# Projecting k and v of the first three time units once, with their four-tap convolution on ScalarE and VectorE, in an AdaLN delta-rule block

## The chip, the cores and the metric

The kernel runs on one core of one Trainium2 chip. The metric is device time in microseconds (us) of one execution, as the median over several runs. The core has five instruction streams. TensorE does the matmuls, VectorE the elementwise work and the 32x32 transposes, and ScalarE the activations (and copies with a scale). GpSimd does small fills and copies, and SyncE issues most transfers. In the profile they are PE (with its weight loads as PEld), DVE, ACT, POOL and SP.

## The reference

The whole is one transformer block with adaptive layer norm, on 16 sequences of 512 tokens of width 128: attention of the delta-rule kind and then a mixture of 16 experts. Only the beginning of the attention matters here:

```python
def _causal_conv(x, w):                      # w: [128 channels, 4 taps]
    xp = jnp.pad(x, ((0, 0), (K - 1, 0), (0, 0)))
    return sum((xp[:, i:i + l, :] * w[:, i][None, None, :] for i in range(K)))

h = _layernorm(x, axis=-1) * (1 + ca) + sa
q_lin = silu(_causal_conv(h @ Wq, conv_q_w))
k_lin = silu(_causal_conv(h @ Wk, conv_k_w))
v_lin = silu(_causal_conv(h @ Wv, conv_v_w))
```

q, k and v of 8 heads of 16 then go through the chunkwise delta rule (chunks of 32 tokens, a state carried from chunk to chunk). There are also two FIR filters of v (3 and 31 taps), gates from a small network, norms, the output projection and the experts.

A causal convolution after a projection can be done in two ways. Either the projection is done once and the four taps are applied to its output (a shifted multiply and add for each tap). Or each tap is folded into the weights, and four matmuls with four shifted views of h are summed in PSUM.

## The kernel before

The kernel has four stages, each a block with its own streams and a barrier behind it: `stage_setup` (weights, modulation, the layer norm of the first 128 tokens of each sequence), `stage_front` (projections, delta rule), `stage_back` (gates, norms, output projection, router) and `stage_ffn` (experts). The change is in the first two.

**Layout.** A time unit t (0 to 15) is 32 tokens of all 16 sequences, 512 columns. The channels are the 128 partitions. `hT` holds the normalized h with three columns of the past ahead of it; `tokens(t, tap)` is the view of unit t shifted by a tap.

**The order in stage_front.** Each engine's stream is written out by hand as a loop over steps i from -6 to 15. In step i unit i+5 is projected (k, v, q, the gate network f0 and f1, then the `dense` group of small matmuls), unit i+4 gets its short FIR, its gates and its scaled k, unit i+3 its two triangular products (`gl`, `ga`), and unit i its step of the recurrence. From step -2 on VectorE also solves triangular systems (`solve`). So steps -5, -4 and -3, in which units 0, 1 and 2 are projected, hold the least work of the pipeline's fill.

**TensorE.** `project` (L735 to L745) does one kind in two halves of two taps, with other groups between the halves; each matmul shows as two records in the trace. The order in a step is: k first half, `sm` of the unit before (it needs the copy of `dense` in SBUF), `gl`, k second half, v first half, `ga`, v second half, four transposes of the layer norm's rows (`x`), q whole, f0 and f1, `dense`. All of these but `gl` and `ga` write two PSUM banks in turn, and `free_bank` waits until the last but one user of the bank has been emptied: v waits for k's activation (`silu_k`), q for v's (`v_raw`).

**ScalarE**, in a step: tanh for beta and the copy of the gates' logits (L594, L597, both behind VectorE's transpose of `sm`, L916), Silu of k (L607), its square (L611), normalized rows of x (L622), masked copies of q and of the scaled k of the unit before (L629, L632), Silu of v and its scaling by rho (L639, L641), the modulated h (L660), Silu and square of q (L677, L680), two Gelus (L684), the copy of `dense` (L701). In every second step there is also one Sqrt (L601).

**VectorE**, in a step: layer norm's shift (L896), the short FIR of the unit before (L902, L904, L906) and its transpose (L910), the transpose of `sm` (L916), of L (L920), the chain that scales k (L925 to L942), the mask of `ga` (L971), the transposes of k (L977) and v (L982), the layer norm statistics of x (L989, L992).

**GpSimd** does the inverse root of the layer norm (L557, L560) for the next rows, and the copies of the columns of the past (`v_halo` L546, `hT` L551).

**SyncE** loads all weights in `stage_setup` (L152); VectorE waits for all of them ahead of L317. In `stage_front` it loads the next rows of x after v of the step is transposed.

The wait that paces v, and that of q, are these:

```python
emptied = {"k": "silu_k", "v": "v_raw", ...}
def free_bank(pe, kind, n):
    if before[kind, n]:
        other, m = before[kind, n]
        need(pe, s[emptied[other]], m)
    return ps_p[bank[kind, n]]
```

Of the kernel before, what the change touches and what calls it, by code (L numbers as in the profile page):

```python
# [18 lines left out]
ALU = mybir.AluOpType  # L19
# [91 lines left out]
def stage_setup(nc, g, a):  # L111

    DRAWN = 3 + 3 * NQ + NB // 2 - 1
    with ExitStack() as stack:
# [7 lines left out]
        Wqkv = k.sb("Wqkv", [P, 3, D])  # L122
# [21 lines left out]
            + [(taps_row[:, n, :], w.rearrange("(u o) k -> u (o k)", u=1).broadcast_to([P, D * TAPS])) for n, w in enumerate(a.taps)] \  # L144
            + [(W2[:, :, :], a.fus_W2.rearrange("(m p) n -> p m n", p=P)), (floor_W[:, :], a.floor_W), (Wb[:, :], a.Wb)] + g.weights
# [245 lines left out]
def stage_front(nc, g, a):  # L391


    with ExitStack() as stack:
# [28 lines left out]
        attn = [k.sb(f"f_attn{u}", [P, NI, C]) for u in range(D_A)]  # L423
        r = k.sb("f_r", [P, W])
        u_wide, u_tok = k.sb("f_u_wide", [P, NB * 64]), k.sb("f_u_tok", [P, W])
# [11 lines left out]
                   state_ready r_ps r_ready u_ps u_ready u_copied s_ps o1_ps o_ps o_turned o_copied fir_ready y_ps y_kept gate_step shifted gates_exp q_root v_raw""".split()  # L437
# [37 lines left out]
        def free_bank(pe, kind, n):  # L475

            if before[kind, n]:
                other, m = before[kind, n]
                need(pe, s[emptied[other]], m)
            return ps_p[bank[kind, n]]  # L480

        def tokens(t, first):

            return hT[t // 4 % 2][:, :, t % 4 * C + first:t % 4 * C + first + C]

# [48 lines left out]
        @block.gpsimd  # L534
        def _(pool):
            pool.memset(state[1][:, :], 0.0).then_inc(s["state_ready"], 1)
            pool.memset(minus_half, -0.5).then_inc(s["ln_half"], 1)
            for i in range(FIRST, NCH):
                t, n = unit(i + 5), tile(i + 5)
                if t is not None:  # L540
                    need(pool, s["short_done"], t - 2)
                    if t == 0:
                        pool.memset(v_pad[0][:, :, 0:FIR_S - 1], 0.0).then_inc(s["v_halo"], 1)
                    else:
                        need(pool, s["silu_v"], t - 1)
                        pool.tensor_copy(v_pad[t % 2][:, :, 0:FIR_S - 1], v_pad[1 - t % 2][:, :, C:]).then_inc(s["v_halo"], 1)  # L546
                if n is not None:
                    j, rows = n // 4 + 1, slice(4 * (n % 4), 4 * (n % 4) + 4)
                    need(pool, s["dense_ps"], 4 * j - 5)
                    need(pool, s["h_ready"], n - 4)  # L550
                    pool.tensor_copy(hT[j % 2][:, rows, 0:TAPS - 1], hT[1 - j % 2][:, rows, P:]).then_inc(s["halo_ready"], 1)  # L551
                n1 = tile(i + 6)
                if n1 is not None:
                    need(pool, s["ln_var"], n1)
                    need(pool, s["ln_ready"], n1 - 1)
                    need(pool, s["xh_ready"], n1 - 1)
                    pool.tensor_scalar(rstd, mv[:, :, 1], LN_EPS, None, ALU.add).then_inc(s["ln_eps"], 1)  # L557
                    need(pool, s["ln_eps"], n1)
                    pool.wait_ge(s["ln_half"], 1)
                    pool.tensor_tensor(rstd, rstd, minus_half, ALU.pow).then_inc(s["ln_inv"], 1)  # L560

        @block.scalar
        def _(act):
# [20 lines left out]

            for i in range(FIRST, NCH):
# [17 lines left out]
                if t is not None:  # L603
                    need(act, s["k_ps"], t)
                    need(act, s["ga_ps"], t - D_K)
                    need(act, s["k_turned"], t - D_K)
                    act.activation(k_cm[t % D_K][:, :], ps_p[bank["k", t]][:, :], ACT.Silu).then_inc(s["silu_k"], 1)  # L607
                    need(act, s["silu_k"], t)
                    need(act, s["dense_ps"], t - 1)
                    need(act, s["sm_ps"], t - 1)  # L610
                    act.activation(square[0][:, :], k_cm[t % D_K][:, :], ACT.Square).then_inc(s["square_k"], 1)  # L611
# [22 lines left out]
                if t is not None:  # L634
                    need(act, s["v_ps"], t)
                    need(act, s["v_turned"], t - 2)
                    need(act, s["short_done"], t - 2)
                    need(act, s["v_halo"], t - 1)
                    act.activation(v_pad[t % 2][:, :, FIR_S - 1:], by_seq(ps_p[bank["v", t]][:, :]), ACT.Silu).then_inc(s["v_raw"], 1)  # L639
                    need(act, s["v_raw"], t)  # L640
                    act.activation(v_pad[t % 2][:, :, FIR_S - 1:], v_pad[t % 2][:, :, FIR_S - 1:], ACT.Copy, scale=g.rho[:, :]).then_inc(s["silu_v"], 1)  # L641
# [32 lines left out]
                if t is not None:  # L674
# [6 lines left out]
                    for m in range(2):  # L681
                        need(act, s[f"f{m}_ps"], t)
                        need(act, s["dense_ps"], t - 1)
                        act.activation(hid[m][:, :], ps_p[bank[f"f{m}", t]][:, :], ACT.Gelu, bias=g.fus_b1[:, m:m + 1]).then_inc(s[f"gelu_{m}"], 1)  # L684
                if i == -1:
                    keep_fir(2)
# [17 lines left out]
        def _(pe):  # L704
# [132 lines left out]
        def _(dve):  # L837
# [24 lines left out]

            by_head = lambda x: x[:, :].rearrange("p (n d) -> p n d", d=DH)
# [10 lines left out]
            for i in range(FIRST, NCH):  # L874
# [74 lines left out]
                if d is not None:  # L949
# [3 lines left out]
                    need(dve, s["o_copied"], d - 1)  # L953
                    dve.transpose(u_wide[:, :].rearrange("p (b g z) -> p b g z", b=NB, g=G2), ps_a[:, :].rearrange("p (b i g) -> p b g i", b=NB, g=G2)).then_inc(s["u_ready"], 1)  # L954
# [7 lines left out]
                if i == NCH - 1:  # L962
# [3 lines left out]
                    dve.tensor_tensor(by_head4(g.y0), by_head4(g.y0), g.kept[0].gate[:, :, 1:2].broadcast_to([P, 4 * NI, DH]), ALU.mult)  # L966
                part(0)
# [5 lines left out]
                part(1)  # L973
                if t is not None:
# [3 lines left out]
                    need(dve, s["silu_v"], t)  # L978
                    if t >= 4 and v_stores(t % D_V, t) > 0:
                        dve.wait_ge(v_out[t % D_V], 16 * v_stores(t % D_V, t))  # L980
                    need(dve, s["w_ready"], t - D_V)
                    dve.transpose(by_seq(v_of(t)), v_pad[t % 2][:, :, FIR_S - 1:]).then_inc(s["v_turned"], 1)  # L982
                part(2)
                if n1 is not None:
# [8 lines left out]
                    last.then_inc(s["ln_var"], 1)  # L993
                part(3)
# [626 lines left out]
def adaln_block_kernel(nc, L0_attn_hidden_states, L0_attn_Wq, L0_attn_Wk, L0_attn_Wv, L0_attn_Wb, L0_attn_conv_q_w,  # L1621
# [25 lines left out]
    with ExitStack() as stack:  # L1647
# [17 lines left out]
        g.heads_host = host  # L1665
        flat = lambda x: x.rearrange("p a b -> p (a b)")
# [55 lines left out]
```

## Time and profile before

| | us |
|---|---|
| median of 3 runs | 991.09 |
| lowest and highest run | 988.64, 997.46 |
| span of the profiled execution | 985.6 |

Of the profiled execution, TensorE is busy for 80% of the span, VectorE for 77%, ScalarE for 43% and GpSimd for 16%. The profile counts only the span from the first to the last instruction, and it is one execution; the median of the runs is 5.5 us above it. `stage_front` begins at 27.0 us and ends near 616 us. Its steps -5, -4 and -3 lie at 27.0 to 46.1, 46.1 to 66.3 and 66.3 to 89.6 us.

### The profile page before, as it was taken

The numbers are of one execution on the slowest core, as the hardware profiler recorded it, in microseconds if no ns is written. First come the engines' busy times: TensorE is split into PE (matmuls) and PEld (weight loads), VectorE is DVE, ScalarE is ACT, GpSimd is POOL, SyncE is SP. The second block draws the span as 40 slices with busy tenths as digits, with TensorE's granted clock in tenths as the row PEclk, the third lists the DMA queues.
The fourth block names the chain that finished last, engine by engine and source line by source line (L and its number), as shares of the span: only waits on it lengthen the run. The fifth ranks groups of instructions, "written<-read, shape, count | busy, mean of one in ns | idle before, by whom it ended". The sixth has DMA issues, their size and how long they took to land. (4 is left out here: it accounts for less than half of the span.)

```text
span 985.6 us, 43320 instructions
## 1 busy us (share of the span) xinstructions
PE 786.1 (80%) x19441; PEld 495.3 (50%) x19441; DVE 761.1 (77%) x1664; ACT 426.2 (43%) x837; POOL 157.7 (16%) x212
## 2 busy tenths in 40 slices
PE   3888989899898998999955554799988631999981
PEld 2334456555555555555555543656543301666781
DVE  6344987999999998898997877688998746677542
ACT  4567456466564663634521030257756721212000
POOL 2100100101001000000000000011111104777752
PEclk9999989999999999999997677689998875999996
DMA  4400010110111101011001000955545231344477
GB/s 119 85 23 23 23 35 32 40 53 26 52 42 41 42 15 41 31 41 37 20 31 57 14 15 25 290 148 136 153 104 142 58 96 29 105 128 110 67 178 185
DMA packets 96914, 71.25 MB, mean 72 GB/s; under 512 B 18217, under 2 KB 83417, under 8 KB 96729
## 3 DMA queue, kind: packets, MB, share of 16 engines
q1 hardware_dynamic: 88536, 61.40, 22.0%
q0 software_dynamic: 6080, 6.04, 3.6%
q8 instruction: 153, 2.51, 1.0%
q10 hardware_dynamic: 2112, 1.05, 0.4%
q14 instruction: 33, 0.26, 0.1%
HBM read 39.99 MB, written 28.46 MB: 69 GB/s over the span
## 5 line engine op out<-in xcount | busy, mean ns | idle before, releaser
L743 PE MATMUL ps_p<-hT,Wconv 128*128 128x512 f32 x384 | 192.4, 626 | 19.1 <-ACT f_k_cm L607 9.1
L851 DVE TENSOR_TENSOR f_L<-f_L,f_prod 128x60 f32<-128x60 f32 (+14 forms) x240 | 121.2, 505 | 8.3
L848 DVE TENSOR_TENSOR f_prod<-f_L 128x60 f32<-128x60 f32 (+14 forms) x240 | 119.0, 496 | 6.0
L743 PEld LDWEIGHTS ps_p<-hT,Wconv 128*128 128x128 f32 x384 | 66.7, 192 | 85.6 <-issue 64.2
L1433 POOL DMA_INDIRECT got<-xh_dram,slot_row x64 | 61.6, 962 | 50.0 <-DVEq L1572 30.8
L709 PE MATMUL ps_a<-f_TT,f_r 32*32 32x64 f32 x2048 | 40.0, 241 | 29.2 <-DVE f_r L890 14.3
L709 PEld LDWEIGHTS ps_a<-f_TT,f_r 32*32 32x32 f32 x2048 | 37.0, 123 | 39.1 <-issue 24.3
L1517 ACT ACTIVATE act_g<-pe_g 128x512 f32<-128x512 f32 x32 | 17.4, 595 | 80.1 <-PE pe_g L1481 80.1
L557 POOL TENSOR_SCALAR f_ln<-f_mv 128x4 f32<-128x4 f32 x12 | 4.2, 352 | 280.7 <-DVE f_mv L992 280.7
L1441 POOL DMA_INDIRECT out_dram<-y_slots,slot_row x28 | 44.5, 1589 | 21.2 <-DMA out_dram<-y_slots,slot_row 12.0
L1200 PE MATMUL b_ps_y<-b_v_rest,fir 32*32 32x64 f32 x768 | 42.3, 283 | 2.3 <-issue 2.3
L1199 PE MATMUL b_ps_y<-b_v_rest,fir 32*32 32x64 f32 x768 | 42.0, 284 | 2.4 <-DMA b_v_rest<-v_tok_dram 2.4
L709 PE MATMUL ps_b<-f_q_cm,f_state 32*32 32x64 f32 x2048 | 35.4, 220 | 6.7 <-issue 6.6
L594 ACT ACTIVATE f_bn<-f_sm_tok 128x32 f32<-128x32 f32 x16 | 3.7, 230 | 84.4 <-DVE f_sm_tok L916 84.4
L709 PE MATMUL ps_b<-f_attn,f_u_tok 32*32 32x64 f32 x2048 | 34.2, 219 | 7.1 <-issue 7.1
L709 PEld LDWEIGHTS ps_b<-f_q_cm,f_state 32*32 32x32 f32 x2048 | 31.6, 108 | 16.4 <-issue 16.3
L709 PEld LDWEIGHTS ps_b<-f_attn,f_u_tok 32*32 32x32 f32 x2048 | 31.1, 108 | 16.3 <-issue 16.3
L567 ACT ACTIVATE f_o_tok<-f_u_wide 128x256 f32<-128x256 f32 x32 | 11.5, 408 | 62.8 <-DVE f_u_wide L1000 62.8
L1459 PE MATMUL pe_x<-ident,got 128*128 128x128 f32 x64 | 10.6, 293 | 33.9 <-DMA got<-xh_dram,slot_row 33.9
L709 PEld LDWEIGHTS ps_a<-gate_host,f_k_cm 32*32 32x32 f32 x2048 | 30.5, 107 | 13.9 <-issue 13.8
L567 ACT ACTIVATE f_u_tok<-f_u_wide 128x256 f32<-128x256 f32 x32 | 11.6, 408 | 57.6 <-DVE f_u_wide L954 57.6
L709 PEld LDWEIGHTS ps_b<-f_heads_q,f_k_cm 32*32 32x32 f32 x2048 | 30.0, 106 | 12.7 <-issue 12.7
(336 smaller groups left out, 1931.4 us busy)
## 6 DMA issues: line engine op xcount, KB each, us to landing
w<-in_L_ffn_w_dram SPq DMA_DIRECT2D x48, 128.0 KB, 2.4
s_tok_dram<-f_s_tok SPq DMA_DIRECT2D x16, 256.0 KB, 2.0
o_tok_dram<-f_o_tok SPq DMA_DIRECT2D x16, 256.0 KB, 2.2
b_s_in<-s_tok_dram SPq DMA_DIRECT2D x16, 256.0 KB, 2.9
b_o_in<-o_tok_dram SPq DMA_DIRECT2D x16, 256.0 KB, 3.0
b_x_in<-_attn_hidden_states_dram SPq DMA_DIRECT2D x64, 64.0 KB, 2.1
out_dram<-b_x SPq DMA_DIRECT2D x64, 64.0 KB, 1.8
xh_dram<-b_xh SPq DMA_DIRECT2D x64, 64.0 KB, 1.8
```

Of the source, the lines that this page charges most:

```text
L557: pool.tensor_scalar(rstd, mv[:, :, 1], LN_EPS, None, ALU.add).then_inc(s["ln_eps"], 1)
L567: last = act.activation(by_seq(out[:, :])[:, :, n * DH:(n + 1) * DH], by_seq(wide[:, :])[:, :, 48 * n:48 * n + DH], ACT.Copy)
L709: last = pe.matmul(out(b, q), lhs(b, q), rhs(b, q), start=start(b), stop=stop, skip_group_check=True)
L743: last = pe.matmul(ps[:, :], g.Wconv[:, which, tap, :], tokens(t, tap), start=(tap == 0), stop=(tap == TAPS - 1))
L848: dve.tensor_tensor(tmp, M[:, :, m + 1:, m:m + 1].broadcast_to([P, 2, rows, cols]), M[:, :, m:m + 1, 0:cols].broadcast_to([P, 2, rows, col ...
L851: dve.tensor_tensor(M[:, :, m + 1:, 0:cols], M[:, :, m + 1:, 0:cols], tmp, ALU.add).then_inc(s["solved"], 1)
L1199: pe.matmul(out, g.fir[quad(q), c, 1, :], now, start=True, stop=False, skip_group_check=True)
L1200: last = pe.matmul(out, g.fir[quad(q), c, 0, :], past, start=False, stop=True, skip_group_check=True)
L1433: pool.indirect_dma_start(got[t % AHEAD][:, n * D:(n + 1) * D], None, flat_xh, bass.IndirectOffsetOnAxis(ap=g.slot_row[:, t, n:n + 1], axi ...
L1441: pool.indirect_dma_start(flat_out, bass.IndirectOffsetOnAxis(ap=g.slot_row[:, e, n:n + 1], axis=0), y[:, e, n, :], None, compute_op=ALU.add)\
L1459: last = pe.transpose(ps_x[:, n * P:(n + 1) * P], got[t % AHEAD][:, n * D:(n + 1) * D], g.ident[:, :])
L1517: last = act.activation(act_g[:, m, :], ps_g[m][:, :], ACT.Silu)
```

## The change

For units 0, 1 and 2 (`RAW = 3`) k and v are projected by one matmul each, with the plain weights and the unshifted view. It is issued where the first half was, and the second half is gone. The later units are left as they were, and so is q in all units.

ScalarE then takes the projection out of PSUM twice: one plain copy into `raw`, and one scaled by the last tap into the destination. VectorE adds the other three taps from shifted views of `raw` in place, three instructions for k and three for v. ScalarE applies Silu in place after that. Silu of k and its square move behind the two copies of v. Silu of v and its scaling move behind the two Gelus, ahead of the copy of `dense`. VectorE transposes v (`turn_v`) after the layer norm statistics, and not ahead of them. GpSimd fills or copies the three columns of the past of `raw`, at the start of the step and ahead of `v_halo`.

The bank of k or v is free (`k_kept`, `v_kept`) after the second copy. `stage_setup` loads the taps a second time, as 128x4 tiles (three more DMAs in SyncE's row), and the plain weights stay in SBUF beyond it, in a buffer that later serves as the fourth `attn` tile. `raw` uses the space of `u_wide` and `u_tok`, which is first needed in step 0.

The diff, cut to its core:

```diff
+RAW = 3
@@ stage_setup
-        Wqkv = k.sb("Wqkv", [P, 3, D])
+        Wqkv = g.Wqkv
+            + [(g.taps[:, n, :], w) for n, w in enumerate(a.taps)] \
@@ stage_front
-                need(pe, s[emptied[other]], m)
+                need(pe, s[other + "_kept" if other in raw and m < RAW else emptied[other]], m if m < RAW or other != "v" else m - RAW)
+        def first_tap(act, t, kind, which, dst):
+            need(act, s[kind + "_raw_halo"], t)
+            act.activation(raw[kind][:, :, TAPS - 1:], by_seq(ps_p[bank[kind, t]][:, :]), ACT.Copy)
+            act.activation(dst, by_seq(ps_p[bank[kind, t]][:, :]), ACT.Copy, scale=g.taps[:, which, TAPS - 1:]).then_inc(s[kind + "_kept"], 1)
+        def other_taps(dve, t, kind, which, dst):
+            need(dve, s[kind + "_kept"], t)
+            for tap in range(TAPS - 1):
+                if tap > 0:
+                    need(dve, s[kind + "_step"], 2 * t + tap - 1)
+                dve.scalar_tensor_tensor(dst, raw[kind][:, :, tap:tap + C], g.taps[:, which, tap:tap + 1], dst, ALU.mult, ALU.add)\
+                   .then_inc(s[kind + ("_step" if tap < TAPS - 2 else "_mixed")], 1)
@@ GpSimd
+                if has_raw(t):
+                    for kind in "kv":
+                        need(pool, s[kind + "_mixed"], t - 1)
+                        if t == 0:
+                            pool.memset(raw[kind][:, :, 0:TAPS - 1], 0.0).then_inc(s[kind + "_raw_halo"], 1)
+                        else:
+                            pool.tensor_copy(raw[kind][:, :, 0:TAPS - 1], raw[kind][:, :, C:]).then_inc(s[kind + "_raw_halo"], 1)
@@ ScalarE, where Silu and square of k were
+                    if has_raw(t):
+                        first_tap(act, t, "k", 1, by_seq(k_cm[t % D_K][:, :]))
@@ ScalarE, where Silu and scaling of v were
+                    if has_raw(t):
+                        first_tap(act, t, "v", 2, v_pad[t % 2][:, :, FIR_S - 1:])
+                        need(act, s["k_mixed"], t)
+                        act.activation(k_cm[t % D_K][:, :], k_cm[t % D_K][:, :], ACT.Silu).then_inc(s["silu_k"], 1)
+                        square_of_k(t)
@@ ScalarE, behind the two Gelus
+                if has_raw(t):
+                    need(act, s["v_mixed"], t)
+                    act.activation(v_pad[t % 2][:, :, FIR_S - 1:], v_pad[t % 2][:, :, FIR_S - 1:], ACT.Silu).then_inc(s["v_silu"], 1)
+                    need(act, s["v_silu"], t)
+                    scale_v(t)
@@ TensorE, project()
+                if has_raw(t) and kind in raw:
+                    if half == 0:
+                        pe.matmul(ps[:, :], g.Wqkv[:, which, :], tokens(t, TAPS - 1), start=True, stop=True).then_inc(s[kind + "_ps"], 1)
+                    return
@@ VectorE
+                if has_raw(t):
+                    other_taps(dve, t, "k", 1, by_seq(k_cm[t % D_K][:, :]))
                 part(0)
                 ...  (mask of ga)
                 part(1)
+                if has_raw(t):
+                    other_taps(dve, t, "v", 2, v_pad[t % 2][:, :, FIR_S - 1:])
                 ...  (transpose of k; for the later units that of v; part(2), layer norm statistics)
+                if has_raw(t):
+                    turn_v(t)
                 part(3)
```

## Rows read from the trace of the kernel before

**Rows 1.** Busy time in three stretches, the steps -5, -4 and -3.
```profile
core 0: us, PE busy (x) PEld busy (x) DVE busy (x) ACT busy (x) POOL busy (x), PEclk, DMA share, GB/s
27.00:46.10 19.10, 17.32 (x42) 6.79 (x42) 6.79 (x24) 10.49 (x18) 3.61 (x10) 1.00 0.58 110
46.10:66.30 20.20, 16.12 (x46) 6.22 (x45) 8.29 (x23) 15.80 (x26) 1.57 (x4) 1.00 0.08 28
66.30:89.60 23.30, 20.27 (x301) 9.66 (x300) 10.55 (x25) 15.12 (x31) 1.57 (x4) 1.00 0.08 24
```
**Rows 2.** Timeline of TensorE: start us, duration us, engine, line, operation, xcount, idle before.
```profile
27.00 9.51 PE L743 MATMUL ps_p<-hT,Wconv 128*128 128x512 f32 x16 [7.11 <-PEq L114]
...
37.19 3.71 PE L743 MATMUL ps_p<-hT,Wconv 128*128 128x512 f32 x8 [0.25 <-ACT f_v_pad L639]
...
57.36 3.71 PE L743 MATMUL ps_p<-hT,Wconv 128*128 128x512 f32 x8 [0.98 <-ACT f_v_pad L639]
...
73.65 1.99 PE L743 MATMUL ps_p<-hT,Wconv 128*128 128x512 f32 x4 [0.69 <-ACT f_k_cm L607]
```
**Rows 3.** Timeline of ScalarE, from q of unit 0 to q of unit 2.
```profile
40.94 0.60 ACT L677 ACTIVATE f_q_cm<-ps_p 128x512 f32<-128x512 f32 x1 [1.65 <-PE ps_p L743]
...
43.51 1.27 ACT L684 ACTIVATE f_hid<-ps_p,fus_b 128x512 f32<-128x512 f32 x2
...
49.73 0.23 ACT L594 ACTIVATE f_bn<-f_sm_tok 128x32 f32<-128x32 f32 x1 [1.13 <-DVE f_sm_tok L916]
...
50.29 1.28 ACT L607 ACT_TABLE_LOAD   x1
...
52.75 1.63 ACT L622 ACTIVATE f_xh<-f_x_in,f_ln 128x128 f32<-128x128 f32 x4
54.28 1.32 ACT L629 ACTIVATE f_heads_q<-f_q_cm,pair_mask 128x512 f32<-128x512 f32 x2
...
56.73 0.58 ACT L639 ACTIVATE f_v_pad<-ps_p 128x512 f32<-128x512 f32 x1
57.34 0.73 ACT L641 ACTIVATE f_v_pad<-f_v_pad,rho 128x512 f32<-128x512 f32 x1
57.97 1.49 ACT L660 ACTIVATE hT<-ps_p,mod 128x128 f32<-128x128 f32 x4
61.11 0.60 ACT L677 ACTIVATE f_q_cm<-ps_p 128x512 f32<-128x512 f32 x1 [1.65 <-PE ps_p L743]
...
69.91 0.23 ACT L594 ACTIVATE f_bn<-f_sm_tok 128x32 f32<-128x32 f32 x1 [2.93 <-DVE f_sm_tok L916]
...
77.62 1.33 ACT L629 ACTIVATE f_heads_q<-f_q_cm,pair_mask 128x512 f32<-128x512 f32 x2 [1.83 <-PE ps_b L709]
...
84.47 0.60 ACT L677 ACTIVATE f_q_cm<-ps_p 128x512 f32<-128x512 f32 x1 [1.65 <-PE ps_p L743]
```
**Rows 4.** Timeline of VectorE, the short FIR of unit 0, the transpose of `sm` of unit 1.
```profile
41.37 0.48 DVE L902 TENSOR_SCALAR f_short<-f_v_pad,w_short 128x512 f32<-128x512 f32 x1
...
43.45 0.71 DVE L910 STREAM_TRANSPOSE f_s_tok<-f_short 128x512 f32<-128x512 f32 x1
...
69.16 0.72 DVE L916 STREAM_TRANSPOSE f_sm_tok<-ps_p 128x512 f32<-128x512 f32 x1 [4.79 <-PE ps_p L761]
```
**Rows 5.** Timeline of GpSimd, the inverse root ahead of step -5.
```profile
31.72 1.05 POOL L560 TENSOR_TENSOR f_ln<-f_ln 128x4 f32<-128x4 f32 x1
```
**Rows 6.** Timeline of TensorE, what ran behind three gaps.
```profile
126.93 3.78 PE L743 MATMUL ps_p<-hT,Wconv 128*128 128x512 f32 x4 [3.68 <-ACT f_k_cm L607]
...
493.56 1.10 PE L761 MATMUL ps_p<-f_squarek,spread 128*128 128x512 f32 x2 [2.34 <-ACT f_squarek L701]
...
552.84 3.63 PE L709 MATMUL ps_a<-f_TT,f_r 32*32 32x64 f32 x128 [5.58 <-DVE f_r L890]
```
**Rows 7.** Busy time in one stretch behind the last of those gaps; columns as in rows 1.
```profile
557.00:560.00 3.00, 2.15 (x147) 2.15 (x151) 2.90 (x5) 0.88 (x3) 0.00 (x0) 0.50 0.02 5
```
**Rows 8.** Timeline of VectorE, the first instruction behind the wait for all weights.
```profile
21.15 0.16 DVE L317 TENSOR_TENSOR w_norm<-w_norm 128x1 f32<-128x1 f32 x1
```

More of the change, by code:

```diff
@@ L484, in tokens, with has_raw @@
             return hT[t // 4 % 2][:, :, t % 4 * C + first:t % 4 * C + first + C]
+        def has_raw(t):
+            return t is not None and t < RAW
+        def first_tap(act, t, kind, which, dst):
[9 more added lines that the diff above has]
+                   .then_inc(s[kind + ("_step" if tap < TAPS - 2 else "_mixed")], 1)
         def heads_of(x, b, q):
@@ L583, in keep_fir, with square_of_k, scale_v @@
                                fir_bank(f)[:, :].rearrange("p (c n) -> p n c", c=8), ACT.Copy).then_inc(s["y_kept"], 1)
+            def square_of_k(t):
+                need(act, s["silu_k"], t)
+                need(act, s["dense_ps"], t - 1)
+                need(act, s["sm_ps"], t - 1)
+                act.activation(square[0][:, :], k_cm[t % D_K][:, :], ACT.Square).then_inc(s["square_k"], 1)
+            def scale_v(t):
+                act.activation(v_pad[t % 2][:, :, FIR_S - 1:], v_pad[t % 2][:, :, FIR_S - 1:], ACT.Copy, scale=g.rho[:, :]).then_inc(s["silu_v"], 1)
             for i in range(FIRST, NCH):
@@ L606, in _ @@
                     need(act, s["k_turned"], t - D_K)
[L607 to L611, printed above, removed]
+                    if has_raw(t):
+                        first_tap(act, t, "k", 1, by_seq(k_cm[t % D_K][:, :]))
+                    else:
+                        act.activation(k_cm[t % D_K][:, :], ps_p[bank["k", t]][:, :], ACT.Silu).then_inc(s["silu_k"], 1)
+                        square_of_k(t)
                 if i == -1:
@@ L638, in _ @@
                     need(act, s["v_halo"], t - 1)
-                    act.activation(v_pad[t % 2][:, :, FIR_S - 1:], by_seq(ps_p[bank["v", t]][:, :]), ACT.Silu).then_inc(s["v_raw"], 1)
-                    need(act, s["v_raw"], t)
-                    act.activation(v_pad[t % 2][:, :, FIR_S - 1:], v_pad[t % 2][:, :, FIR_S - 1:], ACT.Copy, scale=g.rho[:, :]).then_inc(s["silu_v"], 1)
+                    if has_raw(t):
+                        first_tap(act, t, "v", 2, v_pad[t % 2][:, :, FIR_S - 1:])
+                        need(act, s["k_mixed"], t)
+                        act.activation(k_cm[t % D_K][:, :], k_cm[t % D_K][:, :], ACT.Silu).then_inc(s["silu_k"], 1)
+                        square_of_k(t)
+                    else:
+                        act.activation(v_pad[t % 2][:, :, FIR_S - 1:], by_seq(ps_p[bank["v", t]][:, :]), ACT.Silu).then_inc(s["v_raw"], 1)
+                        need(act, s["v_raw"], t - RAW)
+                        scale_v(t)
                 if i == -1:
@@ L861, in then, with turn_v @@
                 dve.wait_ge(s["gate_step"], done)
+            def turn_v(t):
+                need(dve, s["silu_v"], t)
+                if t >= 4 and v_stores(t % D_V, t) > 0:
+                    dve.wait_ge(v_out[t % D_V], 16 * v_stores(t % D_V, t))
+                need(dve, s["w_ready"], t - D_V)
+                dve.transpose(by_seq(v_of(t)), v_pad[t % 2][:, :, FIR_S - 1:]).then_inc(s["v_turned"], 1)
             by_head = lambda x: x[:, :].rearrange("p (n d) -> p n d", d=DH)
@@ L977, in _ @@
                     dve.transpose(k_tok[t % D_KT][:, :], k_cm[t % D_K][:, :]).then_inc(s["k_turned"], 1)
[L978 to L982, printed above, removed]
+                if t is not None and not has_raw(t):
+                    turn_v(t)
                 part(2)
@@ L993, in _ @@
                     last.then_inc(s["ln_var"], 1)
+                if has_raw(t):
+                    turn_v(t)
                 part(3)
@@ L1665, in adaln_block_kernel @@
         g.heads_host = host
+        g.attn_host = k.sb("attn_host", [P, NI * C])
+        g.Wqkv = g.attn_host[:, 0:3 * D].rearrange("p (n d) -> p n d", n=3)
+        g.taps = g.attn_host[:, 3 * D:3 * D + 3 * TAPS].rearrange("p (n k) -> p n k", n=3)
         flat = lambda x: x.rearrange("p a b -> p (a b)")
```

12 lines of the change are left out of this document (9 added, 3 removed).

## The prediction

> **What bounds the kernel now.** I read the busy shares of the three steps that the change touches first, then the timelines of the engines side by side, asking at each wait who ended it last. The profile's own chain of waits only covers the experts at the end and says nothing here. The stages follow each other behind barriers, and from step -2 on the code is the same, so what counts is how late step -2 begins.
>
> The busy shares [rows 1] make TensorE look like the bound: 17.3 of 19.1, 16.1 of 20.2 and 20.3 of 23.3 us. The timeline says otherwise. TensorE's waits are ended by ScalarE: q starts right behind v's Silu in steps -5 and -4, v starts right behind k's Silu in step -3 [rows 2]. ScalarE in turn waits for TensorE at q [rows 3]. So a step is a loop through several engines. It has two marks on ScalarE that I use: Q, the Silu of q (40.94, 61.11, 84.47), and S, the tanh behind the transpose of `sm` (49.73, 69.91; the third lies the same 8.8 us behind its Q) [rows 3]. Before:
> - From Q to S, 8.8 us in each step: square, table load, Gelus (end at 43.51 + 1.27 = 44.78, so Q + 3.84), `dense`, two taps of k, `sm`, transpose.
> - From S to the next Q, 61.11 - 49.73 = 11.38 in step -4 and 84.47 - 69.91 = 14.56 in step -3. The second is longer as `gl` and `ga` stand in TensorE's row. There v's first half and `ga` take from 73.65 to the masked copies at 77.62, 3.97 us [rows 2, 3].
>
> **What is removed.** Of k and v three taps of four go, 6 matmuls a unit, 12 records. q's eight records take 3.71 us [rows 2], so some 0.45 a record and 5.4 us a unit, 16 us of TensorE in all. Little of it is on the loop. In step -4, v and the second half of k run while ScalarE does its 4 us of rows and masked copies [rows 3]. On the loop are only half of k's first half, and in step -3 k's second half and half of v's first half.
>
> **What is added, on the way from S to Q.** First come two copies out of PSUM in place of one Silu. The nearest rows are Silu of v at 0.58 and a scaled pass at 0.73 [rows 3], and two masked copies without a wait between them take 1.32. I take 1.2 a pair; the bounds are 1.1 and 1.35. Then comes what has moved behind the copies of v: table load 1.30 (1.28 in its row and a gap), Silu of k 0.62, square 0.55, modulation 1.49, together 3.96 us. Only then can Silu of q start. The other way to Q is v's bank free, then q, 61.11 - 57.36 = 3.75 [rows 2, 3]; the longer one counts, 3.96.
> - Step -4: tanh and copy 0.56, k's copies 1.2, rows of x 1.53, masked copies 2.45, v's copies 1.2, then 3.96: 10.9. Against 11.38 that is **-0.5**.
> - Step -3: 0.56, copies 1.2, one tap of v and `ga` 3.97 - 0.96 = 3.0, masked copies 2.45, copies 1.2, 3.96: 12.4. Against 14.56 that is **-2.2**. Here TensorE was on the loop, and the change gains.
> - Step -5 begins at 27.0 for both. ScalarE may not copy k before GpSimd has filled the past columns, and that instruction stands behind the inverse root, which ends at 32.77 [rows 5]. So k's one matmul, done by about 29, waits: copies to 34.1, rows of x to 35.7, v's copies to 36.9, and 3.96 gives Q at 40.9. Before it was 40.94: **0**. The eight slow records at the start (16 took 9.51 where q's 8 take 3.71 [rows 2]) buy nothing.
>
> **What is added, on the way from Q to S.** Gelu ends at Q + 3.84 as before. Now ScalarE goes on with the load of Silu's table again (1.30), Silu of v (0.62) and the scaling (0.73): v is ready at Q + 6.5. Behind it, in VectorE's order, stand v's transpose (0.75 with its wait), shift (0.1), the short FIR with its transpose (41.37 to 44.16, 2.79) and only then the transpose of `sm` (0.72) [rows 3, 4]. S is at Q + 10.9. Before, v was turned long ago and VectorE waited 4.79 us for `sm` [rows 4]. TensorE's `sm` is late too (the copy of `dense` stands behind v's scaling), but at about Q + 8.1 with the transpose it isn't last. So +2.1 a step, in three steps: **+6.3**. That S is what step -2 begins with: its tanh, load, Silu of k, v, `ga` and all of VectorE's solving stand behind it.
>
> **Hidden.** VectorE's three taps cost 0.8 each: the short FIR's second and third tap are the same instruction, and take 43.45 - 41.37 - 0.48 = 1.6 together [rows 4]. That is 2.4 us for k and as much for v. VectorE is busy for 7 to 11 us of a step [rows 1]. From k's second copy to Silu of k ScalarE itself spends 1.53 + 2.45 + 1.2 + 1.3 = 6.5 us (9.5 in step -3, with `ga` ahead), room for k's 2.4 and for what stands ahead of it. Were that cover gone, each set would cost up to 2.4. A second tanh table load would fall into the wait ahead of S; whether one is needed decides nothing. The three small DMAs of the setup are hidden too: the first instruction that waits for all weights starts at 21.15 with no idle ahead of it [rows 8], so they landed while VectorE did other work. If that cover were short, each would cost what SyncE takes to issue it. The next rows of x are loaded later, as SyncE waits for v's transpose, in step -5 until about Q + 7.3 = 48. They are wanted behind Silu of k of the next step, over 10 us on, so nothing.
>
> **The clock.** TensorE's work is thinner, so its gaps grow. Behind a gap of 3.68 us four records took 3.78 us in place of 1.99; behind one of 5.58, 128 small ones took 3.63, and the granted clock was still 0.50 (the lower level, 1.2 GHz) some 5 us on, in broken work. Behind a gap of 2.34 the two records ran at the usual pace [rows 2, 6, 7]. The changed kernel has gaps of about 5 us (from k and v of unit 0 to the first transposes, 30.6 to 35.7), 4.6 (from `sm` of unit 0 to v of unit 1) and 3.3 (before q of unit 2). What suffers is q, which has 0.2 us of slack against ScalarE's 3.96. A slow stretch of 3.8 us costs half of itself. In step -5 the transposes use 1.2 us of it up: 1.3 - 0.2 = 1.1. In step -4, 1.9 - 0.2 = 1.7. In step -3 the gap lies between the rows, so half, 0.75. Sum **+3.55**; bounds 0 (the clock never falls) and 3 x 3.35 = 10 (all three q at half speed).
>
> **Sum.** 6.3 - 0.5 - 2.2 + 3.55 = +7.15. The profiled span of 985.6 would become 992.8. The runs' median is 991.1, and the same on that is 998.2.
>
> **The table switches against the skill.** The row shows a load of 1.28 us with 0.02 to 0.04 around it [rows 3]. The Trainium skill (ScalarE: Activation LUTs, What ACT_TABLE_LOAD costs) gives the same load but adds a drain of about 1.38 us, and asks to batch calls by table set, which speaks against this change. By that page the added switch in front of v's Silu would cost 2.66 in each of the three steps, an estimate of 4.1 us more in all, some 1002. The trace does not agree with the drain here, so I don't count it.
>
> **Rivals.**
> - *The clock holds* (gaps of 3 to 5 us do not lower it in this work): +3.6, **994.7**. For it speaks that the records at the gaps lie in stretches of mixed work. Against it, every row behind a gap over 3.5 us is slow.
> - *The clock stays low through whole steps*, as rows 7 hint: all three q at half speed, +13.6, **1004.7**. The thinner the work, the likelier. Against it, q, f0 and f1 are 5 us of unbroken matmul.
> - *A switch costs more than its row* (a drain shows when the pipe is full). I bound it by the idle that rows show around a load, up to one load's length again: 3 x 1.28, **1002**. The page above speaks for it, the rows against.
> - *Other side: v's late tail is hidden.* If VectorE's transpose of `sm` did not wait behind the short FIR, S would follow TensorE, with one tap of k fewer: 3 x -0.9, and with -2.7 from the other way, -5.4: **985.7**. It decides if v is ready by Q + 4.3, not Q + 6.5. Against it stands the program order of both engines.
> - *The full 16 us come back*, 975: TensorE would have to be what sets each step. The waits in rows 2 speak against it.
>
> **How the numbers follow.** My sum 0.50; the clock holds 0.20; it stays low 0.14; dearer switch 0.04; tail hidden 0.08; full gain 0.04. The runs of before lie 9 us apart, so a median of a few carries some 3 us of its own. About 1% is what a measurement of this kernel can tell from no change: 981.2 to 1001.0. Faster by over 1%: only the full gain, 0.04. Slower by over 1%: three quarters of the low clock, the dear switch, and the top of my own sum, 0.18. Within 1%: 0.78. For 8 in 10 I leave out the two gains but for a part of the first, and the top of the low clock: 990 to 1004.
>
> **What would show it.** Right: Q of unit 0 within 0.5 us of 40.9 if the clock holds, 42 if not; 10.9 us from each Q to the next tanh, with VectorE busy ahead of it and ScalarE idle; a table load between the second Gelu and Silu of v in three steps; TensorE's gap ahead of v of unit 1 ended by ScalarE's copy, and a granted clock under 1.00 between 30 and 65 us; step -2's Silu of k at about 104 in place of 96.68, and everything after it shifted by that alone. Wrong: `sm`'s transpose waiting for TensorE (then the tail is hidden), Silu of k waiting for VectorE's taps (cover gone), ScalarE's pair of copies far from 1.2 us, or a later stage that moves by itself.

## The result and the profile after

| | before | changed |
|---|---|---|
| median of 14 runs each, us | 993.62 | 1004.66 |
| lowest run, us | 985.87 | 996.49 |
| span of the profiled execution, us | 985.6 | 1006.2 |

One run of the kernel before took 1225.51 us, and the ratio leaves it out. The ratio is 1.0105, with a 95% interval of 1.0081 to 1.013: the changed kernel is slower by 1%, some 10.4 us. The forecast had the sign right and the size too small (998.2, range 990 to 1004), so the time lies just above the range.

The two marks of the prediction, Silu of q (Q) and the tanh behind the transpose of `sm` (S), can be read again in the changed kernel. ScalarE, timeline (start us, duration us, engine, line, operation, xcount, idle before):

```profile
43.10 0.60 ACT L722 ACTIVATE f_q_cm<-ps_p 128x512 f32<-128x512 f32 x1 [2.39 <-PE ps_p L797]
...
45.67 1.26 ACT L729 ACTIVATE f_hid<-ps_p,fus_b 128x512 f32<-128x512 f32 x2
46.96 1.28 ACT L732 ACT_TABLE_LOAD   x1
48.25 0.63 ACT L732 ACTIVATE f_v_pad<-f_v_pad 128x512 f32<-128x512 f32 x1
48.92 0.72 ACT L622 ACTIVATE f_v_pad<-f_v_pad,rho 128x512 f32<-128x512 f32 x1
...
53.77 0.23 ACT L633 ACTIVATE f_bn<-f_sm_tok 128x32 f32<-128x32 f32 x1 [1.85 <-DVE f_sm_tok L978]
...
59.73 0.67 ACT L498 ACTIVATE f_v_pad<-ps_p,attn_host 128x512 f32<-128x512 f32 x1
60.29 0.63 ACT L681 ACTIVATE f_k_cm<-f_k_cm 128x512 f32<-128x512 f32 x1
...
66.89 0.60 ACT L722 ACTIVATE f_q_cm<-ps_p 128x512 f32<-128x512 f32 x1 [3.92 <-PE ps_p L797]
...
77.56 0.23 ACT L633 ACTIVATE f_bn<-f_sm_tok 128x32 f32<-128x32 f32 x1 [3.66 <-DVE f_sm_tok L978]
...
94.12 0.60 ACT L722 ACTIVATE f_q_cm<-ps_p 128x512 f32<-128x512 f32 x1 [4.00 <-PE ps_p L797]
...
104.79 0.23 ACT L633 ACTIVATE f_bn<-f_sm_tok 128x32 f32<-128x32 f32 x1 [2.67 <-DVE f_sm_tok L978]
...
108.21 0.60 ACT L649 ACTIVATE f_k_cm<-ps_p 128x512 f32<-128x512 f32 x1
```

From Q to S it now takes 10.67 us in each step (43.10 to 53.77, 66.89 to 77.56, 94.12 to 104.79), where it took 8.8 [rows 3]. The load of Silu's table and the two passes over v stand between the Gelus and v's transpose. VectorE, timeline, what follows them:

```profile
49.67 0.71 DVE L923 STREAM_TRANSPOSE v<-f_v_pad 128x512 f32<-128x512 f32 x1 [8.81 <-ACT f_v_pad L622]
50.31 0.12 DVE L958 SCALAR_TENSOR_TENSOR f_ln<-f_mv,f_ln 128x4 f32<-128x4 f32 x1
50.35 0.47 DVE L964 TENSOR_SCALAR f_short<-f_v_pad,w_short 128x512 f32<-128x512 f32 x1
...
52.43 0.71 DVE L972 STREAM_TRANSPOSE f_s_tok<-f_short 128x512 f32<-128x512 f32 x1
53.07 0.67 DVE L978 STREAM_TRANSPOSE f_sm_tok<-ps_p 128x512 f32<-128x512 f32 x1
...
56.03 2.28 DVE L506 SCALAR_TENSOR_TENSOR f_k_cm<-f_spare,attn_host,f_k_cm 128x512 f32<-128x512 f32 x3
```

VectorE waits 8.81 us for v and then works through to the transpose of `sm` without idle; in [rows 4] it stood 4.79 us idle there and waited for TensorE. The three taps of k (56.03, 2.28 us) end at 58.3, two us before Silu of k at 60.29: hidden, as forecast.

TensorE, timeline:

```profile
35.79 1.09 PE L853 MATMUL ps_p<-ident,f_xh 128*128 128x128 f32 x4 [5.13 <-ACT f_xh L661]
36.77 6.30 PE L797 MATMUL ps_p<-hT,Wconv 128*128 128x512 f32 x8
...
55.42 1.86 PE L794 MATMUL ps_p<-hT,attn_host 128*128 128x512 f32 x2 [4.06 <-ACT f_k_cm L498]
...
60.46 6.40 PE L797 MATMUL ps_p<-hT,Wconv 128*128 128x512 f32 x8 [2.32 <-ACT f_v_pad L498]
...
79.21 1.75 PE L794 MATMUL ps_p<-hT,attn_host 128*128 128x512 f32 x2 [0.75 <-ACT f_k_cm L498]
80.90 2.96 PE L759 MATMUL ps_b<-f_heads_q,f_k_cm 32*32 32x64 f32 x128
...
87.60 6.48 PE L797 MATMUL ps_p<-hT,Wconv 128*128 128x512 f32 x8 [3.16 <-ACT f_v_pad L498]
```

q's eight records take 6.30, 6.40 and 6.48 us in the three units, where they took 3.71 [rows 2]. Busy time in four stretches of the changed kernel; the third number from the end is the granted clock:

```profile
core 0: us, PE busy (x) PEld busy (x) DVE busy (x) ACT busy (x) POOL busy (x), PEclk, DMA share, GB/s
55.00:60.00 5.00, 2.71 (x6) 1.01 (x6) 3.25 (x6) 5.00 (x11) 0.00 (x0) 0.57 0.00 2
60.00:65.00 5.00, 4.54 (x6) 1.97 (x7) 4.01 (x12) 2.94 (x7) 0.27 (x2) 0.50 0.00 0
85.00:90.00 5.00, 2.40 (x3) 1.18 (x4) 2.68 (x5) 4.97 (x11) 0.00 (x0) 0.64 0.00 0
90.00:95.00 5.00, 5.00 (x9) 1.96 (x8) 1.66 (x9) 0.97 (x3) 1.26 (x2) 0.68 0.01 2
```

For units 1 and 2 the clock is at the lower of its levels (0.50, 1.2 GHz) during most of q, where [rows 1] have 1.00. For unit 0 this column doesn't show it: from 36.8 to 43.0 us it reads 1.00, although q's records are as slow as in the other two, and in the second execution of this kernel (e11) it reads 0.64 in the same stretch. There the low clock is read from the length of the records.

**The fill.** One number is used below for every kernel: the time from the first matmul of `stage_front` to Silu of k of unit 3 in step -2. From there on the changed and the old kernel run the same instructions. The changed kernel has 108.21 - 26.91 = 81.3 us. For the kernel before, its row on ScalarE is

```profile
96.68 0.60 ACT L607 ACTIVATE f_k_cm<-ps_p 128x512 f32<-128x512 f32 x1
```

and 96.68 - 27.00 = 69.7 us. The difference is 11.6 us, about the whole loss of 10.4. It carries on undiminished at first: the next tanh comes 31.15 us after the third one in the changed kernel (135.94 - 104.79), against 31.16 before (124.43 - 93.27).

### The profile page after: what moved, and what is told of

Its sections match the earlier page's. It is cut to its first block and busy times, and to the rows that moved or that the text cites. A ratio compares the mean times of both kernels' runs of the same rounds, so it can differ in the third digit from the quotient of the medians.

```text
span 1006.2 us, 43293 instructions
## 1 busy us (share of the span) xinstructions
PE 791.9 (79%) x19405; PEld 502.2 (50%) x19405; DVE 772.3 (77%) x1682; ACT 434.0 (43%) x850; POOL 158.3 (16%) x218
## 5 line engine op out<-in xcount | busy, mean ns | idle before, releaser
L797 PE MATMUL ps_p<-hT,Wconv 128*128 128x512 f32 x336 | 176.3, 650 | 15.0 <-ACT f_k_cm L649 8.4
L797 PEld LDWEIGHTS ps_p<-hT,Wconv 128*128 128x128 f32 x336 | 61.0, 201 | 73.5 <-issue 51.1
L759 PE MATMUL ps_a<-f_TT,f_r 32*32 32x64 f32 x2048 | 41.8, 245 | 26.2 <-DVE f_r L952 11.6
L759 PE MATMUL ps_b<-f_q_cm,f_state 32*32 32x64 f32 x2048 | 38.7, 230 | 7.0 <-issue 7.0
L759 PEld LDWEIGHTS ps_b<-f_q_cm,f_state 32*32 32x32 f32 x2048 | 34.4, 115 | 17.2 <-issue 17.2
L759 PEld LDWEIGHTS ps_b<-f_heads_q,f_k_cm 32*32 32x32 f32 x2048 | 33.2, 114 | 14.4 <-issue 14.4
L759 PE MATMUL ps_a<-gate_host,f_k_cm 32*32 32x64 f32 x2048 | 34.5, 220 | 5.8 <-issue 5.8
L597 ACT ACTIVATE f_spare<-f_spare 128x256 f32<-128x256 f32 x32 | 11.6, 408 | 63.6 <-DVE f_spare L1019 63.6
L759 PE MATMUL ps_b<-f_heads_q,f_k_cm 32*32 32x64 f32 x2048 | 36.1, 227 | 1.9 <-issue 1.8
L722 ACT ACTIVATE f_q_cm<-ps_p 128x512 f32<-128x512 f32 x16 | 9.6, 597 | 63.2 <-PE ps_p L797 63.2
```

The lines of the kernel that those rows point to most:

```text
L759: last = pe.matmul(out(b, q), lhs(b, q), rhs(b, q), start=start(b), stop=stop, skip_group_check=True)
```

## The experiments

Each kernel was timed against the kernel before on the same chip, in 6 to 14 runs; the fill and the q's are read in one profiled execution, or in two where the table says so.

| kernel | fill, us | q of units 0, 1, 2, us | ratio (95%) |
|---|---|---|---|
| before | 69.7 | 3.7, 3.7, 3.7 | 1 |
| changed | 81.3 | 6.3, 6.4, 6.5 | 1.0105 (1.0081 to 1.013) |
| changed, second execution | 76.9 | 6.0, 3.7, 6.7 | |
| e1, same TensorE work | 73.0 | 3.6, 3.6, 3.7 | 1.0039 (1.0013 to 1.0066) |
| e2, v ahead of q | 70.3 | 5.1, 5.5, 5.4 | 1.0031 (1.0001 to 1.0061) |
| e3, both | 73.5 | 3.7, 3.7, 3.7 | 1.0011 (0.9989 to 1.0032) |
| e4, unit 0 alone | 72.1 | 6.2, 3.7, 3.7 | 1.0029 (1.0011 to 1.0047) |
| e5, k alone | 70.6 | 5.2, 3.7, 5.4 | 1.0077 (1.0046 to 1.0109) |
| e5, second execution | 69.4 | 5.4, 3.7, 3.7 | |
| e6, v alone | 75.4 | 3.7, 5.4, 5.2 | 1.014 (1.0096 to 1.0184) |
| e7, k alone, early table | 67.4 | 3.6, 3.7, 3.7 | 0.9993 (0.9967 to 1.002) |
| e8, before, early table | 68.6 | 3.7, 3.7, 3.7 | 0.9978 (0.9948 to 1.0007) |
| e9, k alone, same TensorE work | 72.1 | 3.7, 3.7, 5.4 | 1.0062 (1.0025 to 1.01) |
| e10, e9 with early table | 67.6 | 3.7, 3.7, 3.7 | 0.9977 (0.9952 to 1.0003) |

### e1: is it the clock?

```diff
                 if has_raw(t) and kind in raw:
                     if half == 0:
                         pe.matmul(ps[:, :], g.Wqkv[:, which, :], tokens(t, TAPS - 1), start=True, stop=True).then_inc(s[kind + "_ps"], 1)
+                    for tap in (1,) if half == 0 else (2, 3):
+                        pe.matmul(ps_r[:, :], g.Wconv[:, which, tap, :], tokens(t, tap), start=True, stop=True)
                     return
```

> The changed kernel, but TensorE still runs the removed taps of k and v of units 0 to 2, into a PSUM bank that nobody reads at that time (the result of these 18 matmuls is thrown away; the output is unchanged). ScalarE and VectorE do what they do in the changed kernel. I measure from the first matmul of stage_front to Silu of k of unit 3: 69.7 us before, 81.3 us in the changed kernel. Theory A, the clock is the mis-sized term (TensorE's gaps lower it and q takes 6.3 to 6.5 us in place of 3.7): with the gaps filled q takes 3.7 again, and 73.3 us are left, or up to 74.5, as the thrown-away taps stand ahead of ga in step -3; about 3 to 5 us over before, ratio 1.004. Theory B, what ScalarE and VectorE were given costs 8 us more than I summed: it stays at 80 or more, ratio 1.010.

It came as theory A said. The timeline of TensorE in that kernel:

```profile
37.16 3.61 PE L799 MATMUL ps_p<-hT,Wconv 128*128 128x512 f32 x8
...
58.70 3.61 PE L799 MATMUL ps_p<-hT,Wconv 128*128 128x512 f32 x8
...
82.31 3.71 PE L799 MATMUL ps_p<-hT,Wconv 128*128 128x512 f32 x8 [1.38 <-ACT f_v_pad L498]
```

The fill is 73.0 us, 3.3 over before, and the ratio falls from 1.0105 to 1.0039. Giving TensorE back the very work that the change took away makes the kernel about 6.6 us faster, and the two intervals don't overlap. What is left is what ScalarE and VectorE were given, and in step -3 the thrown-away taps ahead of `ga`.

### e2 and e3: the tail behind the Gelus

e2 moves five lines, the wait for v's taps, Silu and scaling of v, from behind the Gelus to ahead of q:

```diff
+                if has_raw(t):
+                    need(act, s["v_mixed"], t)
+                    ...
+                    scale_v(t)
                 if t is not None:
                     need(act, s["q_ps"], t)
                     ...
-                if has_raw(t):
-                    need(act, s["v_mixed"], t)
-                    ...
-                    scale_v(t)
```

> The changed kernel with Silu and scaling of v of units 0 to 2 moved ahead of Silu of q (they waited behind the two Gelus). The table of Silu is loaded there, VectorE's taps of v end just before, and ScalarE waits for q anyway. If the tail behind the Gelus is what makes each step 1.9 us longer from Silu of q to the next tanh (10.7 against 8.8), that stretch becomes 7.9 (8.8 less one tap of k), 2.8 us less in each of three steps, and the extra table load is gone: first matmul of the front to Silu of k of unit 3 in 73 us, against 81.3. The clock still falls. Ratio to before about 1.003. Rival: the copy of dense and sm on TensorE come last anyway, and the stretch stays above 10: 80 us or more.

In e2 the stretch from Q to S is 7.94, 7.94 and 8.80 us, against 10.67: the tail is gone, and VectorE waits for TensorE at `sm` again. Its timeline in e2:

```profile
49.07 0.72 DVE L978 STREAM_TRANSPOSE f_sm_tok<-ps_p 128x512 f32<-128x512 f32 x1 [3.55 <-PE ps_p L815]
```

The fill is 70.3 us, 11 less than in the changed kernel and 3 less than expected. q at 5.1 to 5.5 us costs little here, since ScalarE is busy until 0.3 us before q is ready. The ratio is 1.0031.

The ratio of e2 is better than that of the changed kernel by 0.7%; the 11 us of fill are against one execution of it, and against its second they are 6.6.

e3 has the edits of e1 and e2 together.

> Both edits together: Silu of v ahead of Silu of q, and the removed taps still run by TensorE into a bank that nobody reads (their result is thrown away; the output is unchanged). If clock and tail are the two causes and independent, the gains add: 81.3 - 7.5 - 8.3 is some 65 to 67 us from the first matmul of the front to Silu of k of unit 3, under the 69.7 of before, ratio 0.997. If they overlap (a shorter tail closes the same gaps), it stays at 69 or more.

This expectation failed: 73.5 us, and not 65 to 67. From S to the next Q it took 11.82 and 15.55 us. ScalarE now waits for nothing from its copies of v to Silu of q, and has a table load, Silu and square of k, the modulation, and Silu and scaling of v to do in it (5.2 us, against q's 3.7). The sum of the two is that of e2 (12.18 and 15.11 us), so q at the upper clock gained nothing. The 3.2 us that e3 has more than e2 lie from Q to S, 10.30, 8.78 and 8.78 us. One thrown-away tap now stands ahead of `sm` (0.84 us in each of two steps). And in step -5 the clock fell in another place, in the `dense` group, where the granted clock is 0.50 from 45.0 to 47.0 us. Its last three records on TensorE take 2.56 us in place of 1.45:

```profile
46.02 2.56 PE L889 MATMUL ps_p<-f_hid,small_w 128*32 128x512 f32 x3
```

The two gains do not add: with v's work in that place, q has slack for the low clock, and the thrown-away taps only cost TensorE time. The ratio, 1.0011, can't be told from e2's.

### e4, e5, e6: which unit, which of k and v

e4 sets `RAW = 1`.

> The changed kernel with the new way for unit 0 alone (RAW = 1). If every unit brings its own loss (its q at the low clock and its tail), a third of the way is lost with it: Silu of q of unit 0 at 43.1 (2.2 late), the next tanh 1.9 later still, so 73.7 us to Silu of k of unit 3, where all three have 81.3; ratio 1.004. If the first step alone lowered the clock for all that follows, it would stay near 78.

72.1 us; 73.7 was expected. q of unit 0 takes 6.2 us and the tail is there once (Q to S 10.68, then 8.80, 8.80), and the units after it are as before. The loss is made unit by unit. The 1.6 us less than expected are in step -4, from S to Q 9.95 instead of 11.38. One table load is about that much: Silu's table was loaded already for v of unit 0, and tanh needs no other.

e5 takes the new way for k alone, e6 for v alone. In e5, `first_tap` and `other_taps` of v are gone and v's Silu and transpose are where they were; in e6 those of k.

> The new way for k of units 0 to 2 alone; v is projected by four taps and takes its Silu where it did before. There is no tail behind the Gelus, and v's four taps keep TensorE at work ahead of q. Silu of q to the next tanh: 7.9 us (8.8 less one tap). Tanh to the next Silu of q: 11.4 in step -4 and 13.9 in step -3 (11.4 and 14.6 before). First matmul of the front to Silu of k of unit 3: 66.3 to 67, against 69.7 before and 81.3 in the changed kernel; q in 3.7 us. Ratio 0.997. If already the thinner k lowers the clock, q takes 5 us or more and it is 70 or above.

> The new way for v alone; k as before. Here stand the tail (10.7 us from Silu of q to the next tanh) and the gap ahead of q. If the loss of the changed kernel is v's: 75 to 80 us from the first matmul of the front to Silu of k of unit 3, with q at 5 to 6.5 us; ratio 1.006 to 1.01. If it takes both parts to lower the clock: 74, q at 3.7 us, ratio 1.004.

The tail is v's: from Q to S e5 has 7.94, 7.94 and 8.80 us, e6 has 10.68, 10.67 and 10.68. v alone makes the fill 5.7 us longer (75.4 us), k alone 1 us, and both together 11.6: the two parts do not simply add. Both ratios missed what was expected, 1.0077 in place of 0.997 and 1.014 in place of 1.006 to 1.01 (see what stays open). But already the thin k of e5 lets the clock fall, which I had called the other case. TensorE in e5:

```profile
35.60 0.63 PE L850 MATMUL ps_p<-ident,f_xh 128*128 128x128 f32 x4 [2.49 <-ACT f_xh L661]
37.42 5.18 PE L794 MATMUL ps_p<-hT,Wconv 128*128 128x512 f32 x8 [1.19 <-ACT f_v_pad L679]
...
79.96 5.40 PE L794 MATMUL ps_p<-hT,Wconv 128*128 128x512 f32 x8 [2.24 <-ACT f_v_pad L679]
```

The longest gap in the front ahead of the slow q's is 2.5 us.

### e7, e8: the table load in the wait

```diff
                     act.activation(dense[:, :], ps_p[bank["dense", t]][:, :], ACT.Copy).then_inc(s["dense_ready"], 1)
+                if unit(i + 6) is not None and (i % 2 == 0 or i < -3):
+                    act.activation(g.full_s[:, :], g.full_s[:, :], ACT.Silu)
```

e7 adds this to e5, e8 to the kernel before.

> As the kernel with k alone, and one Silu of a single column (of a constant that nobody reads any more) behind the copy of dense in each step that no Sqrt follows, so that the load of Silu's table falls into ScalarE's wait for the transpose of sm. The changed kernel's trace showed tanh right behind Silu with no load between, so tanh needs none. If it hides: 1.1 us less in step -4 and 1.3 in step -3, 64 us to Silu of k of unit 3, and up to 3 us less in step -1, where TensorE's gap of 3.7 us shortens; ratio 0.990 to 0.996. If not: as the kernel with k alone.

> The kernel before with that early table load alone. 68.6 us to Silu of k of unit 3 (69.7 before), and step -1 shorter by 1.3 for the load and 1.9 for the clock, if TensorE's gap ahead of v of unit 4 (3.7 us, behind which four records took 3.8) shrinks to 2.4. Ratio 0.994 to 0.998. If the load is hidden anyway: 1.000.

ScalarE in e7, step -3:

```profile
67.73 1.28 ACT L750 ACT_TABLE_LOAD   x1
69.03 0.20 ACT L750 ACTIVATE full_s<-full_s 128x1 f32<-128x1 f32 x1
69.78 0.23 ACT L633 ACTIVATE f_bn<-f_sm_tok 128x32 f32<-128x32 f32 x1 [0.56 <-DVE f_sm_tok L977]
```

The load hides in the wait for `sm`. The fill is 67.4 in e7 (64 expected; the eight records of v of unit 1 took 6.59 us there, and step -4 had 12.65 us from S to Q) and 68.6 in e8, as expected. e7 is 0.8% faster than e5. Against the kernel before, e7 is the same within its interval, and so is e8 (0.9978, with 1 just inside). Step -1 was expected at 30 us in e8, and took 32.8 there (33.2 before), as its slow records stayed; in e7 it took 30.0. The two show how little the gap alone says. TensorE in e7, and then in e8:

```profile
123.27 1.99 PE L796 MATMUL ps_p<-hT,Wconv 128*128 128x512 f32 x4 [2.24 <-ACT f_k_cm L649]
```

```profile
124.42 3.78 PE L745 MATMUL ps_p<-hT,Wconv 128*128 128x512 f32 x4 [2.25 <-ACT f_k_cm L607]
```

The same four records in the same place, behind gaps of 2.24 and 2.25 us: once at the upper level and once at the lower.

### e9, e10: the k-only kernels with TensorE's work restored

> k of units 0 to 2 the new way, v as before, and TensorE still runs k's three removed taps of each unit into a bank that nobody reads at that time (their result is thrown away, the output is unchanged). With k alone the ratio was 1.008, though its profiled execution reached Silu of k of unit 3 only 1 us late, with q of units 0 and 2 at 5.2 and 5.4 us. Theory A, the low clock is the whole loss: q at 3.7 us three times, 67 to 68 us to Silu of k of unit 3, ratio 0.997 to 1.001. Theory B, the new way for k costs later steps something else: the ratio stays at 1.006 or more.

> The same with the early load of Silu's table as well (one Silu of one column behind the copy of dense in each step that no Sqrt follows); the removed taps of k still run, into a bank that nobody reads. If the three findings add (k's shorter wait for sm, the table load hidden, the clock kept up): 64 to 66 us to Silu of k of unit 3 (69.7 before), step -1 in 30 us in place of 33, ratio 0.992 to 0.996. If the thrown-away taps cost as much as the clock gives: 0.998 or more.

e9 is against theory A: 72.1 us and 1.0062. Two of the q's are at 3.7 us, the third is still slow (5.4). The thrown-away taps add 0.86 us from Q to S in two steps (8.80 against 7.94 in e5) and 1.1 us from S to Q in step -3 (16.72 against 15.59). So filling helps only where the filling is free. The ratio meets theory B's condition, but one q at the low clock and these costs stand beside it, so e9 does not separate the two theories. e10 falls short of what was expected: a fill of 67.6 us and not 64 to 66, step -1 in 31.6 us and not 30, a ratio of 0.9977 and not 0.996 or less. It is 1.3% faster than the changed kernel, and its interval against the kernel before ends at 1.0003. But e8, the kernel before with nothing but the early table load, has the same ratio, 0.9978. So the experiments show no gain of projecting k once, and no version that is shown to beat the kernel before.

### e11, e12: second executions

> The changed kernel once more, for a second profiled execution. If the clock falls ahead of q by the kernel's own gaps and not by chance, q takes 6 us or more in all three units again and Silu of k of unit 3 comes 80 to 82 us after the first matmul of the front. If it is chance, at least one q is at 5 us or less.

> The kernel with k alone once more, for a second profiled execution. If its ratio of 1.008 lies in units 0 to 2, Silu of k of unit 3 comes later than the 70.6 us of the first look, up to 75. If it lies in later steps, 70 to 71 again and steps 0 to 14 at 380 us or more (374 in the profiled execution of before).

TensorE in the second profiled execution of the changed kernel:

```profile
36.75 5.96 PE L797 MATMUL ps_p<-hT,Wconv 128*128 128x512 f32 x8
...
60.10 3.71 PE L797 MATMUL ps_p<-hT,Wconv 128*128 128x512 f32 x8 [2.11 <-ACT f_v_pad L498]
...
82.96 6.74 PE L797 MATMUL ps_p<-hT,Wconv 128*128 128x512 f32 x8 [3.15 <-ACT f_v_pad L498]
```

Here q of unit 1 is at the upper level, behind nearly the same wait as in the first execution (2.11 against 2.32 us idle). Its two marks on ScalarE show what step -4 of the changed kernel takes from S to Q without the low clock, 10.43 us:

```profile
53.42 0.23 ACT L633 ACTIVATE f_bn<-f_sm_tok 128x32 f32<-128x32 f32 x1 [1.85 <-DVE f_sm_tok L978]
...
63.85 0.60 ACT L722 ACTIVATE f_q_cm<-ps_p 128x512 f32<-128x512 f32 x1 [1.23 <-PE ps_p L797]
```

The fill is 76.9 us in place of 81.3, and the execution 999.55 us in all. So whether the clock is low at a given q is partly chance: 5 of 6 q's of the changed kernel were slow. The same holds for the k-only kernel (70.6 and 69.4 us): its q of unit 2 took 5.40 us behind a wait of 2.24 us in one execution, and 3.71 us behind 2.23 in the other. Between the ten timed runs of e5 the mean granted clock and the time go together, from 993.65 us at 0.913 to 1005.85 us at 0.893; in other kernels this is looser, and the twelve runs of e10 show no such relation.

**What stays open.** The ratios don't follow the fill everywhere. e5 loses 0.8% with a fill 1 us longer, and e6 1.4% with 5.7 us; some 7 and 8 us lie elsewhere. Part of it can be seen in the profiled executions. From the tanh of step -1 to that of step 11, where these kernels run the same instructions, the kernel before has 374.3 us, e5 379.5 and in its second execution 377.7, e6 383.4, the changed kernel 380.5 and in its second execution 375.7. So for e5 neither of the two cases put down for e12 came as it stood: the fill is not later than at first, and by these marks the later steps took under 380 us, though more than before. Whether the thin work at the start causes this, or each execution differs by itself, isn't shown: of the kernel before there is one profiled execution, and one and the same late step takes up to 4 us more in one kernel's execution than in another's. e5 and e7 differ in nothing but the early table loads, by 3.3 us in the fill, by 3.6 in step -1 (33.6 us to the next tanh in e5, 30.0 in e7), and by 8.3 us in the ratios.

## Why the prediction was right and where it failed

- **What bounds the fill**, a loop through ScalarE with TensorE waiting, and not TensorE with its high busy share: right. Taking 16 us of its matmuls away made the kernel slower, and putting them back (e1) made it faster.
- **Q to S**, 10.9 us and +2.1 a step: measured 10.67 and +1.9, with VectorE's transpose of `sm` last in its row, as said. Without the tail it is 7.9 in e2, the 8.8 less one tap. It was the largest term without the clock: 5.6 us in the three steps, 6.3 forecast.
- **S to Q** without the clock, 10.9 us in step -4: 10.43 in the second execution of the changed kernel, and 10.86 in e1 with its thrown-away taps. In step -3 12.4 was forecast. e1 has 13.04 with the thrown-away taps in the way, and the second execution 15.22 with a q that was 3.03 us slow (6.74 against 3.71), so 12.2 is my estimate.
- **Step -5**, Q at 40.9: 40.80 in e1, 43.10 with the low clock.
- **The sum without the clock**, the first rival, +3.6: the fill of e1 is 3.3 us over before and its ratio 1.0039. By the changed kernel's own marks it is some 2.3 us (5.6 from Q to S, less 0.95 and 2.4 from S to Q).
- **The clock**, +3.55: this is the step that failed. In the changed kernel it is 2.2 us in step -5 (43.10 against 40.9), 2.7 in step -4 (S to Q 13.12 against 10.43) and 4.4 in step -3 (16.56 against the estimate of 12.2), 9.3 in all; giving TensorE its work back in e1 takes 8.3 us off the fill. The mechanism was right and the term was sized at some 40% of it. Three choices made it small. I took the length of the slow stretch from one row (3.78 us [rows 6]) and let the four transposes use it up, where q itself then ran slow for 5 us more. I gave step -3 half a loss because its gap of 3.3 us lay between two rows. And I counted q alone, where v's tap (1.75 us for two records) and `ga` (2.96 in place of 1.99) were slow too. [rows 7] had shown the long stretch at 0.50 in broken work, and I kept it as a rival (the clock stays low, 1004.7, chance 0.14). In mechanism that rival is nearer to what was measured: in all three units q ran slow, though not at half speed throughout (6.3 to 6.5 us, where that would be 7.4). That its number, 1004.7, is also the measured one is luck. It stood for 13.6 us of loss, where the ratio gives 10.4, and the base moved up by 2.5.
- **The median.** The kernel before had 991.09 us when the sum was set on it and 993.62 over 14 runs. That adds 2.5 us to the forecast on the same footing, 1000.7. By the ratio the loss is 10.4 us, where 7.15 was forecast. That the time lies just outside the range depends on the base; that the clock term was too small does not.
- **Table switches.** The load in front of v's Silu is there three times, 1.28 us with no drain in its row (46.96 to 48.24, Silu at 48.25), as weighed. Two loads of my sum are missing: Silu of k in steps -4 and -3 follows its copy at once (59.73, 60.29), as tanh took no load behind Silu. ScalarE's way to Silu of q was then 2.7 us and not 3.96 (from 60.29 to 62.97, with 3.92 us idle up to 66.89), so q's own 3.75 counts. That moves Q by 0.2 us only, but it takes from q the 0.2 us of slack that the clock term had subtracted.
- **Hidden**: VectorE's taps, the setup's loads and the next rows of x were, as forecast; Silu of k never waited for a tap.
- **Afterwards**: the shift reaches the next step whole. In the profiled execution the rest of the kernel adds 9 us more (20.6 in all), which the ratio doesn't have.

## What to carry to other kernels

A busy share of 80 to 90% did not mean that TensorE set the pace: ask who ends each wait before taking its work away, and put what is moved where its successor isn't waiting (v's Silu in front of q instead of behind the Gelus made the kernel 0.7% faster). Work taken from TensorE can be paid for in its clock, and more than once (here in each of three steps): where TensorE only fills gaps, look for what runs right behind them on the way to the end, and size the loss from the longest slow stretch that the trace shows. To tell such a loss apart, give the work back with its result thrown away, where its own time costs nothing: in e1 it told, in e3 and e9 it stood in the way of `sm` and `ga` and the loss could not be read off.

## What was not expected of the hardware

- The same records behind the same gap (2.24 and 2.25 us, e7 and e8) ran once at the upper and once at the lower clock, and so did q of unit 2 in two executions of one kernel (2.24 and 2.23 us, e5). A q was slow with no gap over 2.5 us in the front ahead of it (e5). The length of the gap alone does not decide.
- TensorE's slow stretches were longer than the 3.8 us of [rows 6]: q's eight records took up to 6.74 us, where all at the upper level take 3.7.
- tanh needs no table load behind Silu, nor behind Gelu. One Silu of a single column in a wait (0.20 us and 1.28 for the load) takes the load off the path. In e5 and e7, which differ in nothing else, that goes with 0.8% less time; in e8 against before no gain is shown.
